# Output projection and last linear layer with rounded high and low parts in three passes

**Profile.** How to read it: one execution, slowest core, us unless ns; L and a number is a source line. 1 busy time by engine, 2 the same in 40 slices (tenths; PEclk the granted TensorE clock), 3 DMA queues, 4 the chain that set the end, 5 groups by cost and what they waited for, 6 DMA issues and landing times.

```text
span 1922.1 us, 28406 instructions
## 1 busy us (share of the span) xinstructions
PE 1794.1 (93%) x9920; PEld 1339.0 (70%) x9920; DVE 1313.4 (68%) x3751; ACT 927.6 (48%) x2384; POOL 486.5 (25%) x435
## 2 busy tenths in 40 slices
PE   8989877999999999999999789999989999999986
PEld 7878766787888887878787456777765555555442
DVE  2888887666666666666678898788866565665642
ACT  2322224566566656666655555455524444434441
POOL 0000002333333333333344231101130221221223
PEclk9999989999999999999999999999998999999988
DMA  6000003101010101020000341010022222112200
GB/s 196 14 23 12 12 4 129 45 1 45 1 45 1 45 1 45 1 64 1 1 1 1 88 110 47 1 33 1 1 50 51 57 62 62 35 40 56 57 13 17
DMA packets 48057, 70.59 MB, mean 37 GB/s; under 512 B 7685, under 2 KB 28710, under 8 KB 47916
## 3 DMA queue, kind: packets, MB, share of 16 engines
q1 hardware_dynamic: 47916, 68.78, 12.4%
HBM read 45.13 MB, written 4.23 MB: 26 GB/s over the span
## 4 chain that ended last, share of the span: by engine, by line
PE 65%; DVE 13%; issue 3%; ACT 3%; POOL 1%; DMA 0%; DVEq 0%; SPq 0%; ACTq 0%; POOLq 0%
PE PS L428 4%; PE PS L417 4%; PE PS L691 3%; PE PS L405 3%; PE PS L712 3%; PE PS L721 3%; PE PS L614 3%; PE PS L443 3%; PE PS L680 3%; PE PS L445 3%; PE PS L444 3%; PE PS L659 3%; PE PS L389 3%; PE PS L529 2%; PE PS L530 2%
## 5 line engine op out<-in xcount | busy, mean ns | idle before, releaser
L1611 POOL TENSOR_TENSOR prob<-prob,rsum 128x512 f32<-128x512 f32 (+1 forms) x128 | 190.4, 1487 | 413.7 <-DVE rsum L1270 413.7
L877 ACT ACTIVATE prob<-prob,nmax 128x128 f32<-128x128 f32 (+1 forms) x512 | 225.2, 444 | 0.2 <-DVE nmax L1264 0.2
L1501 DVE TENSOR_REDUCE gmax<-PS 128x2 f32<-128x512 f32 x256 | 164.4, 684 | 76.0 <-PE PS L659 75.8
L1039 ACT ACTIVATE gp<-PS 128x512 f32<-128x512 f32 x256 | 138.8, 596 | 123.2 <-PE PS L680 123.1
L1585 POOL TENSOR_TENSOR rstd<-stat,minus_half 128x1 f32<-128x1 f32 x64 | 37.5, 585 | 625.2 <-DVE stat L1147 625.2
L1264 DVE CUSTOM_DVE_ANT_0 prob<-PS,mask 128x128 f32<-128x128 f32 (+1 forms) x512 | 151.8, 353 | 46.3 <-PE PS L403 44.5
L529 PE MATMUL PS<-x1h,ints 128*128 128x512 f32 x352 | 148.0, 420 | 17.5 <-ACT up L937 8.0
L863 ACT ACTIVATE qtok<-PS 128x256 f32<-128x256 f32 x128 | 49.3, 385 | 207.0 <-DVE r L1242 207.0
L884 ACT ACTIVATE pT<-PS 128x512 f32<-128x512 f32 (+1 forms) x128 | 103.9, 812 | 75.5 <-PE PS L417 73.8
L530 PE MATMUL PS<-x1l,ints 128*128 128x512 f32 x352 | 140.1, 398 | 0.0
L293 PE MATMUL PS<-XT,wq_i 128*128 128x128 f32 x1024 | 120.7, 278 | 0.0
(11 more groups left out here) (195 smaller groups left out, 4472.1 us busy)
## 6 DMA issues: line engine op xcount, KB each, us to landing
wt_o<-in_o_w SPq DMA_DIRECT2D x8, 1024.0 KB, 7.7
qs<-qhi SPq DMA_DIRECT2D x64, 128.0 KB, 2.4
packed<-in_qpack SPq DMA_DIRECT2D x33, 128.0 KB, 2.1
packed<-zeros SPq DMA_DIRECT2D x33, 128.0 KB, 3.0
XT<-in_xT SPq DMA_DIRECT2D x8, 512.0 KB, 3.7
wq_i<-in_wq_i SPq DMA_DIRECT2D x4, 1024.0 KB, 10.5
wt_qn<-in_qnT SPq DMA_DIRECT2D x8, 512.0 KB, 3.6
X<-in_x SPq DMA_DIRECT2D x4, 1024.0 KB, 8.7
```

Source lines behind the costliest of these rows:

```text
L877: ins = act.activation(p, p, ACT.Exp, bias=nmax[i % 3][:, h:h + 1], scale=-1.0, accum_out=psum_[i % 3][:, h:h + 1])
L1501: dve.tensor_reduce(gmax[t % 2][:, :, p2, g], PS[:, GS + a_, :].rearrange("p (h n) -> p h n", h=2), AX.X, ALU.max, negate=True).then_inc(s ...
L1611: pool.tensor_tensor(p, p, rsum[i % 3][:].unsqueeze(2).broadcast_to([P, HC, nk]), ALU.mult).then_inc(sem("prob"), 1)
```

**Timings so far.**

| what | value |
|---|---|
| time, median of 3 runs (range) | 1922.9 us (1921.71 to 1924.04) |
| the profiled execution, its time / its span | 1923.45 us / 1922.1 us |
| TensorE busy over the span | 1794.1 us, 93% |
| VectorE, ScalarE, GpSimd busy | 68%, 48%, 25% |
| 1600 to 1700 us: TensorE, VectorE, ScalarE, GpSimd busy | 95.06, 63.19, 42.87, 26.10 us |
| granted clock: 1400-1450, 1450-1500, 1500-1800, 1850-1900 us | 0.90, 0.93, 1.00, 0.83 |
| TensorE's longest wait after 1400 us: line 700 for VectorE's line 1506 | 17.4 us in 14 times |
| matmuls of the output projection (line 712) | 128, mean 618 ns, busy 63.2 us |
| matmuls of the last linear layer (line 721) | 128, mean 620 ns, busy 63.2 us |

**Computes.**

```python
def _L1_attn_ref(x, Wq, Wk, Wv, Wo, bo):      # 32 query heads, 8 key heads, d = 16
    ...
    att = jnp.einsum('bhgqd,bhkd->bhgqk', q, k) / scale
    att = jax.nn.softmax(att, axis=-1)
    y = jnp.einsum('bhgqk,bhkd->bhgqd', att, v)
    y = y.transpose(0, 3, 1, 2, 4).reshape(b, t, e)
    return y @ Wo.T + bo

def _L1_ffn_ref(x, W, lora_A, lora_B, magnitude):
    base = jnp.einsum('bsi,oi->bso', x, W)
    lora = jnp.einsum('bsr,or->bso', jnp.einsum('bsi,ri->bsr', x, lora_A), lora_B)
    eff_W = W + lora_B @ lora_A
    column_norm = jax.lax.stop_gradient(jnp.sqrt(jnp.sum(eff_W * eff_W, axis=1)))
    return (base + lora) / column_norm[None, None, :] * magnitude[None, None, :]

x = L0_attn_hidden_states
x = _layernorm(x + _L0_attn_ref(x, ...))      # sparse latent attention
x = _layernorm(x + _L0_ffn_ref(x, ...))       # 4-bit weights
x = _layernorm(x + _L1_attn_ref(x, ...))
x = _layernorm(x + _L1_ffn_ref(x, ...))
```

**Patch.** The activations and the weights of the two products become pairs of fp32r tiles, the rounded value and the rest, and each product becomes three matmuls: high by high, high by low, low by high. ScalarE writes the high parts of the weights once, ahead of the loop, and GpSimd the low parts; for each tile ScalarE writes the high part of the activations and VectorE the low part. The activations' tiles are single where they were double. `wo` is loaded later, into the buffers `gp` of the first exponentials, and `yraw` and `ytok` lie in `Wf` once it is split. Some semaphores are merged, and a memset of zeros is shorter.

```diff
-    wo = sb(l1w, "wo", [P, KT, D])
...
-    yraw = [sb(gqa, f"yraw{i}", [P, G * P]) for i in range(2)]
+    yraw = [Wf[:, i, :] for i in range(2)]
+    ytok = [Wf[:, 2 + i, :] for i in range(2)]
     grs = sb(gqa, "grs", [P, G, 4])
-    ytok = [sb(gqa, f"ytok{i}", [P, D]) for i in range(2)]
-    yT = [sb(gqa, f"yT{i}", [P, KT, P]) for i in range(2)]
-    x3T = [sb(gqa, f"x3T{i}", [P, KT, P]) for i in range(2)]
+    yTh = sb(gqa, "yTh", [P, KT, P], F32R)
+    yTl = sb(gqa, "yTl", [P, KT, P], F32R)
+    x3Th = sb(gqa, "x3Th", [P, KT, P], F32R)
+    x3Tl = sb(gqa, "x3Tl", [P, KT, P], F32R)
+    wo = [gp[k // 2][:, k % 2, :] for k in range(KT)]
+    woh = sb(gqa, "woh", [P, KT, D], F32R)
+    wol = sb(gqa, "wol", [P, KT, D], F32R)
+    Wfh = sb(gqa, "Wfh", [P, KT, D], F32R)
+    Wfl = sb(gqa, "Wfl", [P, KT, D], F32R)
...
@@ TensorE, g_output
                 if t == 0:
-                    pe.wait_ge(sem("l1w"), 32)
+                    pe.wait_ge(sem("linear_lo"), 2 * KT)
...
-                m = pe.matmul(PS[:, OUT, :], yT[t % 2][:, k, :], wo[:, k, :], start=(k == 0), stop=(k == KT - 1))
+                pe.matmul(PS[:, OUT, :], yTh[:, k, :], woh[:, k, :], start=(k == 0), stop=False)
+                pe.matmul(PS[:, OUT, :], yTh[:, k, :], wol[:, k, :], start=False, stop=False)
+                m = pe.matmul(PS[:, OUT, :], yTl[:, k, :], woh[:, k, :], start=False, stop=(k == KT - 1))
@@ TensorE, linear2
-                m = pe.matmul(PS[:, OUT, :], x3T[t % 2][:, k, :], Wf[:, k, :], start=(k == 0), stop=(k == KT - 1))
+                pe.matmul(PS[:, OUT, :], x3Th[:, k, :], Wfh[:, k, :], start=(k == 0), stop=False)
+                pe.matmul(PS[:, OUT, :], x3Th[:, k, :], Wfl[:, k, :], start=False, stop=False)
+                m = pe.matmul(PS[:, OUT, :], x3Tl[:, k, :], Wfh[:, k, :], start=False, stop=(k == KT - 1))
@@ ScalarE
         def x3_transposed(t):
-            transposed("x3T", t, x3T[t % 2][:])
+            if t >= 1:
+                act.wait_ge(sem("lin"), t)
+            act.wait_ge(sem("x3T_ps"), t + 1)
+            act.activation(x3Th[:], PS[:, TB2, :].rearrange("p (k n) -> p k n", k=KT), ACT.Copy).then_inc(sem("x3Th"), 1)
 
         def y_transposed(t):
-            transposed("yT", t, yT[t % 2][:])
+            if t >= 1:
+                act.wait_ge(sem("g_out"), t)
+            act.wait_ge(sem("yT_ps"), t + 1)
+            act.activation(yTh[:], PS[:, TB2, :].rearrange("p (k n) -> p k n", k=KT), ACT.Copy).then_inc(sem("yTh"), 1)
+
+        def weights_hi():
+            act.wait_ge(sem("down"), NT)
+            for k in range(KT):
+                act.activation(Wfh[:, k, :], Wf[:, k, :], ACT.Copy).then_inc(sem("linear_hi"), 1)
+            act.wait_ge(sem("wo"), 32)
+            for k in range(KT):
+                act.activation(woh[:, k, :], wo[k], ACT.Copy).then_inc(sem("linear_hi"), 1)
...
@@ ScalarE, exps
+            if t == 0 and h < 2:
+                act.wait_ge(sem("linear_lo"), KT + 2 * h + 2)
...
@@ ScalarE, ahead of the loop
+        weights_hi()
         for i in range(8 * NT):
...
@@ VectorE
+        def x3_lo(t):
+            dve.wait_ge(sem("x3Th"), t + 1)
+            dve.tensor_tensor(x3Tl[:], PS[:, TB2, :].rearrange("p (k n) -> p k n", k=KT), x3Th[:].bitcast(F32),
+                              ALU.subtract).then_inc(sem("x3T"), 1)
+
+        def y_lo(t):
+            dve.wait_ge(sem("yTh"), t + 1)
+            dve.tensor_tensor(yTl[:], PS[:, TB2, :].rearrange("p (k n) -> p k n", k=KT), yTh[:].bitcast(F32),
+                              ALU.subtract).then_inc(sem("yT"), 1)
+
         def tile_work(t, h):
             p = t - 1
+            if h == 0 and p >= 1:
+                x3_lo(p - 1)
             if h == 2 and p >= 0:
                 divide(p, 1)
+            if h == 3 and p >= 0:
+                y_lo(p)
             if h == 3 and p >= 1:
                 linear2(p - 1)
...
@@ GpSimd
-            pool.memset(v32[i][:], 0.0).then_inc(sem("v32_zeros"), 1)
-            pool.wait_ge(sem("v32_zeros"), i + 1)
+            pool.memset(v32[i][:, :, :, HD + 1:32], 0.0)
             pool.memset(v32[i][:, :, :, HD:HD + 1], 1.0).then_inc(sem("v32_ones"), 1)
         for t in range(NT - 4, NT):
             gpsimd_layer_norm(1, t, "ffn")
+        for k in range(KT):
+            pool.wait_ge(sem("linear_hi"), k + 1)
+            pool.tensor_tensor(Wfl[:, k, :], Wf[:, k, :], Wfh[:, k, :].bitcast(F32), ALU.subtract).then_inc(sem("linear_lo"), 1)
+        for k in range(KT):
+            pool.wait_ge(sem("linear_hi"), KT + k + 1)
+            pool.tensor_tensor(wol[:, k, :], wo[k], woh[:, k, :].bitcast(F32), ALU.subtract).then_inc(sem("linear_lo"), 1)
...
@@ SyncE
-        sync.dma_start(wo[:], rows_of(a["woT"])).then_inc(sem("l1w"), 16)
...
         stack(0)
+        sync.wait_ge(sem("down"), NT)
+        for i in range(2):
+            sync.dma_start(gp[i][:], rows_of(a["woT"])[:, 2 * i:2 * i + 2, :]).then_inc(sem("wo"), 16)
         max_rows(0)
```

More of the change, by code:

```diff
@@ L525, in products @@
                 if k == KT - 1 and kind == 0 and s == ADAPT + 7:
-                    pe.wait_ge(sem("ccol"), 1)
+                    pe.wait_ge(sem("adapt_dve"), 1)
                 if k == KT - 1 and kind == 0 and s == ADAPT + 9:
-                    pe.wait_ge(sem("colnorm"), 1)
+                    pe.wait_ge(sem("adapt_dve"), KT + 2)
                 pe.matmul(PS[:, YB + k, :], ints[:, kind, m, k, :], x1h[:, k, :], start=True, stop=False)
@@ L549, in norm_spread @@
         def norm_spread():
-            pe.wait_ge(sem("cdiag"), KT)
+            pe.wait_ge(sem("adapt_dve"), KT + 1)
             pe.wait_ge(sem("y_dve"), 4 * (ADAPT + 8) + 4)
@@ L1042, in evacuate @@
             act.wait_ge(sem("gpv"), 2 * t + u + 1)
-            act.activation(yraw[u][:], PS[:, GY, :], ACT.Copy).then_inc(sem("yraw"), 1)
+            if t == 0 and u == 0:
+                act.wait_ge(sem("linear_lo"), KT)
+            act.activation(yraw[u], PS[:, GY, :], ACT.Copy).then_inc(sem("yraw"), 1)
         def tile_work(t, h):
@@ L1381, in norm_root @@
             dve.wait_ge(sem("adapt_ps"), 1)
-            dve.tensor_copy(ccol[:], PS[:, YB + KT - 1, 0:KT]).then_inc(sem("ccol"), 1)
+            dve.tensor_copy(ccol[:], PS[:, YB + KT - 1, 0:KT]).then_inc(sem("adapt_dve"), 1)
         def norm_spread():
@@ L1386, in norm_spread @@
             for j in range(KT):
-                dve.tensor_scalar(cdiag[:, j, :], ident[:], ccol[:, j:j + 1], None, ALU.mult).then_inc(sem("cdiag"), 1)
+                dve.tensor_scalar(cdiag[:, j, :], ident[:], ccol[:, j:j + 1], None, ALU.mult).then_inc(sem("adapt_dve"), 1)
         def norm_take():
             dve.wait_ge(sem("adapt_ps"), 2)
-            dve.tensor_copy(colnorm[:], PS[:, YB + KT - 1, :]).then_inc(sem("colnorm"), 1)
+            dve.tensor_copy(colnorm[:], PS[:, YB + KT - 1, :]).then_inc(sem("adapt_dve"), 1)
         def norm_scale(k):
             if k == 0:
-                dve.wait_ge(sem("colnorm"), 1)
+                dve.wait_ge(sem("adapt_dve"), KT + 2)
             dve.tensor_tensor(Wf[:, k, :], Wf[:, k, :], colnorm[:], ALU.mult).then_inc(sem("Wf"), 1)
@@ L1541, in tile_work @@
                 divide(t, 0)
-        dve.wait_ge(sem("gqa_tables"), 32)
+        dve.wait_ge(sem("gqa_tables"), 48)
         for step in range(16):
@@ L1573, in vector_gqa @@
             tile_work(NT, h)
+        x3_lo(NT - 1)
         linear2(NT - 1)
@@ L1648, in gpsimd_ffn @@
                 if s == ADAPT + 6:
-                    pool.wait_ge(sem("ccol"), 1)
+                    pool.wait_ge(sem("adapt_dve"), 1)
                     pool.tensor_tensor(ccol[:], ccol[:], minus_half[:, 0:1].broadcast_to([P, KT]),
@@ L1662, in gpsimd_gqa @@
             gpsimd_layer_norm(1, t, "ffn")
+        for k in range(KT):
[4 more added lines that the diff above has]
+            pool.tensor_tensor(wol[:, k, :], wo[k], woh[:, k, :].bitcast(F32), ALU.subtract).then_inc(sem("linear_lo"), 1)
         def add_bias(t):
             if t == 0:
-                pool.wait_ge(sem("l1w"), 32)
+                pool.wait_ge(sem("gqa_tables"), 48)
             pool.wait_ge(sem("x2T"), t + 1)
@@ L1765, in sync_ffn @@
         sync.dma_start(mag[:], a["mag"]).then_inc(sem("lora"), 16)
-        sync.dma_start(wo[:], rows_of(a["woT"])).then_inc(sem("l1w"), 16)
-        sync.dma_start(bo_b[:], a["bo"].partition_broadcast(P)).then_inc(sem("l1w"), 16)
+        sync.dma_start(bo_b[:], a["bo"].partition_broadcast(P)).then_inc(sem("gqa_tables"), 16)
     def sync_gqa():
```

**Predicted.** The prediction took TensorE to set the pace of the last stage. From 1922.9 us it took 25 us for shorter products, added 6 us of loop waits and 5 us at the start: 1909 us, range 1898 to 1918 us.

**Outcome.** The edit hardly moved the run time (-0.46%).

| kernel | time | ratio to the kernel before | 95% interval |
|---|---|---|---|
| before | 1922.67 us, median of 5 | | |
| changed | 1914.33 us, median of 5 (1911.62 to 1915.54) | 0.9954 | 0.994 to 0.9969 |

A forecast was written before the change was run, and what follows sets the result against it.

The forecast's parts named there:

- TensorE sets the pace there: Last stage, from about 1425 us: TensorE busy 95 of 100 us, so its loop savings come off the time, less new waits.
- The saving per product: Both products in the loop: float32 0.91 us, three rounded passes 0.69 us; 0.2 us saved each, 25 us for 128.
- The mean durations don't give the rate: TensorE's matmuls: mean durations in the profile's groups, about 400 ns, overlap and don't give the 0.231 us rate.
- A new wait in the loop, 6 us: Each tile: VectorE's yT subtraction stands ahead of layer norm and next row maxima; 0.4 us new waiting a tile, 6 us.
- The start, 5 us: Loop start: first exponential needs six GpSimd subtractions, the second two more; delay 3 to 5 us, taken as 5.
- The end gains and loses the same: End of the kernel: two more subtractions in series against eight shorter products, about even.
- The other side, VectorE setting each step, 1935 us: Loop tiles: VectorE's two subtractions add 1.4 us each tile, TensorE's saving lost; about 1935 us; slower was given 0.08.

**Why the prediction was right in its direction and too high in its gain.**

The main cause of the outcome is that TensorE sets the pace of the last stage and a 128x512 product costs it less in three fp32r passes than in float32. With one float32 product put back in place of the three passes and all else of the change kept, the kernel took 1930.7 us against 1914.3 us: the passes alone are worth 16 us. All else that the change added costs 7 us of that (1930.7 against 1923.6 us for the kernel before in the same job).

- **TensorE sets the pace there: held.** With one of the three passes left out the kernel took 1886.3 us, 28 us less. In tiles 1 to 13 four fifths of the removed matmul time came off (18.0 of 23.1 us). The rest went to waits for VectorE's row maxima: in every other tile one step stayed at 3.8 us though two matmuls were gone from it, and a pair of score matmuls in it took 1.10 us where an undisturbed one takes 0.62 us. So TensorE sets the pace in most steps, not in all.
- **The saving per product: the step that missed.** The prediction said 0.2 us a product, 25 us in all. It measured 0.15 to 0.16 us: four products with a step's scores and maxima between took 4.36 us before and 3.75 us after. In tiles 1 to 13 the float32 product cost 0.148 us more than the three passes. The float32 price of 0.91 us was read from a stretch of two products that held the change of operation at its front, and the price of the three passes, 3 x 0.231 us, from a stretch without one. In the changed kernel the first matmul behind such a change has 0.32 us to the next start instead of 0.23 us. The mean of the three-pass product over a whole stretch, 0.70 us, and the difference of the two stretches, 0.15 us, give 0.85 us for float32. By 128 products the gross saving is 19 us; between the two kernels that differ in the passes alone, 16 us of it showed.
- **The mean durations don't give the rate: held.** By the mean durations of the profile's rows a product took 1236 ns (output projection) and 1240 ns (linear layer) in two float32 matmuls and takes 1224 and 1267 ns in three fp32r matmuls, no gain at all; the starts make it 150 ns. The Trainium skill (Perfetto Trace Analysis, Identifying the Most-Contended Engine) says that matmul busy time is not a good measure of how close TensorE is to its peak, because pipelined matmuls look smaller in the trace. This case's traces agree on the measure: between 1600 and 1700 us TensorE was busy 95.1 us with 455 instructions before and 93.8 us with 499 after. On the reason they differ: here a matmul looks larger than its share of the time, 0.39 us long with the next 0.23 us behind it.
- **A new wait in the loop, 6 us: the size was near, the cause was half right.** The prediction had VectorE's new subtraction delay the next row maxima. It does so in every other tile (a pair of score matmuls took 0.88 us there, where it took 0.63 us before the change and 0.62 us once VectorE's order was changed). What binds more is the PSUM bank of the result: the output projection waited for VectorE's residual addition, which frees it and stood behind the subtraction. That wait was 6.2 us in 15 times, 3.1 us of it in tiles 1 to 13. With the addition moved ahead of the subtraction, these tiles took 4.4 us less.
- **The start, 5 us: too high.** It cost 2.9 us, and 2.3 us of them went once the weights were split about 10 us sooner. The prediction added up GpSimd's eight subtractions and had the exponentials wait for them. Their times were near (the sixth ended at about 1460.3 us, the eighth at 1462.7 us), but the first exponential, at 1460.83 us, waited for its score and the table load, and the second for the eighth subtraction by 0.8 us at most; that the first exponential came 4.0 us later, as forecast, is luck. What delayed the loop was that two small VectorE operations ran beside GpSimd's and took 1.26 us each instead of 0.21 and 0.28 us, ahead of the transfer that the first scores need. The 0.6 us that stayed with the early split fit the table load of 1.28 us, which has lost its idle time in that run as well; no run took it out alone.
- **The end gains and loses the same: the number held, the reason isn't shown.** From tile 14 on it took 85.6 us before and 85.0 us after, though 28 shorter products are worth 4 us. The granted clock differs between the two traces: behind the last tile's last score it was 0.76 over 38.9 us before and 0.70 over 40.0 us after. The forecast's sum also counted the last eight products, whose gain it had set against the subtractions of the end.
- **The other side, VectorE setting each step, 1935 us: did not happen.** In the loop VectorE was at 70%, and nearly all of its two new subtractions fell into its idle time: they are 1.4 us a tile, and tiles 1 to 13 gave back 0.3 us each.

Together, from the starts in the traces: +0.9 us before the stage, +2.9 us at the start, -11.6 us in tiles 1 to 13 (16.0 us saved as the run with the addition first shows, 4.4 us given back), -0.6 us in the end; -8.3 us in all, with rounding. That the total was missed by 5 us and not by more is in part luck: the saving was put 6 us too high and 4 us of it did not show in the end, against which the wait in the loop and the start were put 4 us too high together. With both orders changed the kernel took 1902.7 us against 1915.2 us for the changed one in the same job, so what was given back in the loop and at the start, 4.8 and 2.3 us by the traces, could be had without giving up the split; the rest of the 12.5 us lies in the end, where the clock differs too.

**What to carry to other kernels.**

To price a matmul form, subtract start times over two like stretches that hold the same other work; neither the mean duration of a row nor one short stretch gives it. When a helper operation is put into an engine's queue ahead of an older one, ask what the older one frees, a PSUM bank here, and not only who needs the new result. One-off preparation belongs into idle time well ahead of the loop, and not beside operations of another engine that it can hold up.

**What the runs showed of the hardware.**

- **fp32r against float32.** A 128x512 product took about 0.85 us in float32 and one fp32r matmul 0.23 us, so three passes are cheaper than one float32 product by 0.15 us. The Trainium skill (FP8 and Floating Point Precision, TensorE Precision Notes) says that true float32 takes four passes through the array. The traces agree nearly: 0.85 / 0.23 = 3.7.
- **VectorE held by GpSimd.** A VectorE cast and a VectorE subtraction on 32x128 elements from SBUF to SBUF took 1.26 us each beside GpSimd's subtractions of 1.25 us and 0.21 and 0.28 us without them, while VectorE's reductions from PSUM kept their 1.29 us for two. The Trainium skill (SBUF — State Buffer, Who interferes with whom) says that the two engines share a pair of ports, that a VectorE copy or cast in a mode that uses both of VectorE's pairs shuts the other engine out, or is shut out, for a whole instruction, that an operation with two SBUF inputs contends with GpSimd's reads, and that a tensor reduction on this chip never does. The times of the cast, the subtraction and the reductions agree with it.
- **The end of the kernel has more than one length.** The run with only the weights split early orders the end as the changed kernel does, and took 80.6 us from tile 14 on instead of 85.0. The granted clock differs. Up to the last tile's last score the two are 0.5 us apart (45.0 and 44.5 us); the other 3.9 us come behind it. Busy time by stretch, the changed kernel and then that run, from 1850 us on and from that score on:

```profile
1850.00:1914.00 64.00, 39.69 (x164) 23.02 (x162) 17.55 (x52) 15.42 (x28) 18.32 (x14) 0.79 0.04 13
1873.80:1913.80 40.00, 20.73 (x70) 12.75 (x70) 9.71 (x28) 3.89 (x7) 11.81 (x9) 0.70 0.04 14
```

```profile
1850.00:1906.00 56.00, 34.24 (x156) 20.69 (x156) 14.37 (x40) 13.63 (x25) 16.56 (x13) 0.85 0.04 15
1870.00:1906.20 36.20, 16.96 (x71) 10.98 (x70) 9.76 (x28) 3.95 (x7) 11.80 (x9) 0.81 0.04 15
```

  At the lower mean TensorE spends more of the end at the lower level, 1.2 GHz, where fp32r matmuls follow each other every 0.43 us, as in the last linear layer of the changed kernel (granted clock 0.50 from 1903 to 1905 us):

```profile
1902.98 0.63 PE L730 MATMUL PS<-Wfl,x3Th 128*128 128x512 f32 x1
1903.41 0.63 PE L731 MATMUL PS<-Wfh,x3Tl 128*128 128x512 f32 x1
```

  The five times of the early split are 1907.5, 1907.8, 1911.6, 1911.8 and 1912.2 us, with a mean granted clock of 0.975 and 0.977 in the first two and of 0.972 to 0.973 in the others. The run with the addition first has the short end too: 36.5 us behind the last score, at 0.80. So of its 9 us, 4.7 us lie in the end, and 3.5 of these stand behind the last score, where the early split gains as much without the new order (3.9 us). In these traces they go with the clock. Whether the new order makes the higher clock likelier stays open: the four times with it are all between 1904.8 and 1907.1 us, and in the last tile it takes the wait of 2.2 us down to 1.5 us.
